# Merging nine stages of a graph-and-transformer kernel into two blocks, and moving one series of scatters forward

## The diff under test

Three things are changed. First, the second placing, the normalization of `x`, its projection to `support` and the sum over the first table become one block: the class `FirstLayer` adds its instructions to those of the second `place_edges` call. All 160 scatters of the first table stand in a row on GpSimd, the table is read back once (24 tiles, then the other 142), and the sum is unrolled over 166 tiles in place of two turns of 84. Second, in the first attention 20 scatters of the second table go ahead of the load of the first keys, 20 ahead of the load of the first queries, the other 120 ahead of the first nine `scale` steps, and none ahead of the last three. Third, the expert sums, the normalization, the up-projection and the edge MLP become one block, `combine_and_edges`: two node tiles are combined in each of the groups 0 to 4 of edges, the normalization lies in group 5, and two node tiles are turned and projected in each of the groups 6 to 10. The edge MLP's weights are loaded by two queues, and the gathered expert rows have a ring of 4 tiles.

```diff
-GE = 14
-GL = 6 * GE
-NS = -(-((E + NT * (TE - 1)) // TE) // GL) * GL
+NS = (E + NT * (TE - 1)) // TE
...
-                for kind, last in (("k", begin[1]), ("q", begin[5])):
+                if send is not None:
+                    table_d, rows, slots = send
+                def send_rows(a, b):
+                    for t in range(a, b):
+                        pool.indirect_dma_start(table_d, bass.IndirectOffsetOnAxis(ap=slots[:, t:t + 1], axis=0),
+                                                rows[:, t, :], None).then_inc(sent, 16)
+                first = 20 if send is not None else 0
+                for n, (kind, last) in enumerate((("k", begin[1]), ("q", begin[5]))):
+                    send_rows(first * n, first * (n + 1))
                     for r in range(RINGS):
                         pool.wait_ge(stored[r], stores_by(last, r))
...
-                if send is not None:
-                    table_d, rows, slots = send
-                    each = EC // len(norms)
-                    ends = [each * x for x in range(len(norms))] + [EC]
+                early_norms = len(norms) - 3
                 for x in range(len(norms)):
                     if send is not None:
-                        for t in range(ends[x], ends[x + 1]):
-                            pool.indirect_dma_start(table_d, bass.IndirectOffsetOnAxis(ap=slots[:, t:t + 1], axis=0),
-                                                    rows[:, t, :], None).then_inc(sent, 16)
+                        end = lambda n: 2 * first + (EC - 2 * first) * min(n, early_norms) // early_norms
+                        send_rows(end(x), end(x + 1))
                     scale(x)
                 pool.wait_ge(scaled, len(norms))
...
+                rest.take(ps, *more)
+                block.gpsimd(rest.gpsimd)
+                block.scalar(rest.scalar)
...
+    def sync(self, sp):
+        for n, h in enumerate((slice(0, NT // 2), slice(NT // 2, NT))):
+            sp.dma_start(self.acc[:, h, :], tiles_of(self.x_d)[:, h, :]).then_inc(self.x_in[n], 16)
+        sp.dma_start(self.w[:, :, :], self.w_d).then_inc(self.w_in, 16)
+        sp.dma_start(self.bias[:, :], self.bias_d.to_broadcast((TN, D))).then_inc(self.bias_in, 16)
+        for i in range(NT):
+            sp.wait_ge(self.p_out, i + 1)
+            sp.dma_start(tiles_of(self.support_d)[:, i, :], self.p[:, i % 2, :]).then_inc(self.stored[i % 2], 16)
+        sp.wait_ge(self.sent, 16 * EC)
+        for n, t in enumerate((slice(0, FIRST_EDGES), slice(FIRST_EDGES, NS))):
+            sp.dma_start(self.edges[:, t, :], self.table[:, t, :]).then_inc(self.edges_in[n], 16)
+    def gpsimd(self, pool):
+        for t in range(EC):
+            pool.indirect_dma_start(self.table_d, bass.IndirectOffsetOnAxis(ap=self.slots[:, t:t + 1], axis=0),
+                                    self.rows[:, t, :], None).then_inc(self.sent, 16)
+        ids = self.edges[:, :, :].bitcast(I32)
+        for st in self.stored:
+            pool.wait_ge(st, 16 * NT // 2)
+        for i in range(NS):
+            self.wait_edges(pool, i)
+            if i >= RING:
+                pool.wait_ge(self.summed, i - RING + 1)
+            pool.indirect_dma_start(self.got[:, i % RING, :], None, self.support_d,
+                                    bass.IndirectOffsetOnAxis(ap=ids[:, i, 0:1], axis=0)).then_inc(self.got_in[i % RING], 16)
...
+        for i in range(NS + 4):
+            if i < NS:
+                self.wait_edges(dve, i)
+                if i >= HOT:
+                    dve.wait_ge(self.summed, i - HOT + 1)
+                dve.tensor_scalar(self.hot[:, i % HOT, :], self.c.iota[:, 0:TN], self.edges[:, i, 1:2], self.edges[:, i, 2:3],
+                                  ALU.is_equal, ALU.mult).then_inc(self.hot_ready, 1)
+            t = i - 4
+            if t >= 0:
+                at = dve.value_load(self.tile_base[0:1, t:t + 1], min_val=0, max_val=NT - 1)
+                dve.wait_ge(self.summed, t + 1)
+                if t:
+                    dve.wait_ge(self.added, t)
+                dst = acc[:, bass.ds(at, 1), :].rearrange("p a b -> p (a b)")
+                dve.tensor_tensor(dst, dst, ps[0:TN, 4 + t % 4, :], ALU.add).then_inc(self.added, 1)
+        dve.wait_ge(self.added, NS)
...
+    AGGR, TURN = NT // 2, NT // 2 + 1
+    column = lambda k: slice(0, 128) if k == 0 else slice(128 + k - 1, 512, 3)
+    pair_of = lambda g, first: (2 * (g - first), 2 * (g - first) + 1) if first <= g < first + NT // 2 else ()
...
+                def turn_nodes(i):
+                    pe.wait_ge(normed, i + 1)
+                    if i >= 1:
+                        pe.wait_ge(up_out, i)
+                    for k in range(DC):
+                        ins = pe.transpose(pn[:, TN * k:TN * k + TN], y[:, i, column(k)], c.ident[0:TN, 0:TN])
+                    ins.then_inc(n_turned, 1)
+                def up_nodes(i):
+                    pe.wait_ge(n_copied, i + 1)
+                    for k in range(DC):
+                        ins = pe.matmul(pn[0:TN, 128 * k:128 * k + 128], n_t[:, i % 2, k, :], up[:, min(k, 1), :],
+                                        start=True, stop=True)
+                    ins.then_inc(up_sum, 1)
...
+                    nodes = pair_of(g, TURN)
                     if g < GROUPS:
-                        if g >= 2:
-                            pe.wait_ge(copied, g - 1)
-                        pe.transpose(ps[0:G1E * 8, 6 + g % 2, 0:TE], attr[:, g * G1E:(g + 1) * G1E, :]
-                                     .rearrange("p t c -> p (t c)"), c.ident[:, :]).then_inc(turned, 1)
+                        if g >= 1:
+                            pe.wait_ge(copied, g)
+                        pe.transpose(pa, attr[:, g * G1E:(g + 1) * G1E, :].rearrange("p t c -> p (t c)"), c.ident[:, :])\
+                            .then_inc(turned, 1)
+                    if nodes:
+                        turn_nodes(nodes[0])
                     if 0 <= g - 1 < GROUPS:
                         one(g - 1)
+                    if nodes:
+                        up_nodes(nodes[0])
                     if 0 <= g - 2 < GROUPS:
                         two(g - 2)
+                    if nodes:
+                        turn_nodes(nodes[1])
                     if 0 <= g - 3 < GROUPS:
                         three(g - 3)
+                    if nodes:
+                        up_nodes(nodes[1])
...
+                def combine(g):
+                    pair = pair_of(g, 0)
+                    for k in range(2):
+                        for i in pair:
+                            if k == 0:
+                                dve.wait_ge(got_s[i % GOT], 32 * (i // GOT + 1))
+                            dve.scalar_tensor_tensor(acc[:, i, :], got[:, i % GOT, k, :], gate[:, k, i:i + 1], acc[:, i, :],
+                                                     ALU.mult, ALU.add).then_inc(added, 1)
+                        dve.wait_ge(added, 4 * g + 2 * k + 2)
+                    for i in pair:
+                        own.mark(dve.bn_stats(stats[:, i, :], acc[:, i, :]))
...
+                    if pair_of(g, 0):
+                        combine(g)
+                    if g == AGGR:
+                        own.join()
+                        for i in range(NT):
+                            own.mark(dve.bn_aggr(mv[:, i, :], stats[:, i, :]))
+                        own.join()
+                        dve.tensor_scalar(root[:, :], mv[:, :, 1], EPS, None, ALU.add).then_inc(var, 1)
...
+                        dve.wait_ge(rooted, 1)
+                        own.step(dve.reciprocal(root[:, :], root[:, :]))
+                        for i in range(NT):
+                            dve.tensor_scalar(y[:, i, :], acc[:, i, :], mv[:, i, 0:1], root[:, i:i + 1],
+                                              ALU.subtract, ALU.mult).then_inc(normed, 1)
...
-            s_t = s0("s0_t", [128, DC, N])
             with hold() as x_sb:
-                with nc.sbuf_tensor("rows0", [TN, EC, ROW], F32) as rows0, nc.sbuf_tensor("slots0", [TN, EC], I32) as slots0:
-                    send0 = (table0, rows0, slots0)
+                with ExitStack() as first:
+                    rows0 = first.enter_context(nc.sbuf_tensor("rows0", [TN, EC, ROW], F32))
+                    slots0 = first.enter_context(nc.sbuf_tensor("slots0", [TN, EC], I32))
                     place("src", "dst", table0, base0, rows0, slots0, NS, TE)
-                    place("dst", "src", table1, base1, rows1, slots1, NS1, 2 * TE, send=send0, columns=range(0, 36))
-                    with nc.sbuf_tensor("n0_t", [128, DC, N], F32) as n_t:
-                        normalize(nc, c, a["x"], targets=[(n_t, None, None)], send=send0, columns=range(36, 80))
-                        project_tokens(nc, c, n_t, DC, kview(a["L0_gnn_weight"]), support, send=send0, columns=range(80, 121))
-                    graph_sum0(nc, c, table0, base0, support, a["x"], a["L0_gnn_bias"], x_sb, send0, range(121, EC))
```

(134 more changed lines are left out.)

283 lines of the change are left out of this document (127 added, 156 removed).

## The program it belongs to

```python
edge_index = stack([src, dst])
x = x + L0_gnn(layernorm(x), edge_index, edge_weight)      # support = ln @ W; out[src] += support[dst] * edge_weight; + bias
x = x + L0_ffn(layernorm(x))                               # attention, then top-2 of 64 experts
#   y  = h @ w2 + b2 ; ys = y[ef, posc] * gate ; moe = ys.reshape(T, 2, H).sum(1)
x = x + L1_gnn(layernorm(x), edge_attr_4, edge_attr_8, edge_index)
#   x0, x1 = node features @ W_up0, W_up1
#   h = edge_attr_8; three times h = 1.679 * silu(h @ W / sqrt(n))   (8 -> 64 -> 64 -> 64), for each of 20000 edges
#   messages of h, x[sender] and edge_attr_4, summed by receiver
x = x + L1_ffn(layernorm(x))                               # three attentions and an MLP
```

## The kernel as it stood

| | before |
|---|---|
| median of 3 runs | 3831.18 us (3827.61 to 3833.74) |
| profiled execution, its own time | 3832.34 us |
| its span | 3830.6 us |
| mean granted TensorE clock | 0.907 |
| PE busy | 2985.5 us (78%) |
| DVE busy | 2146.5 us (56%) |
| ACT busy | 1609.9 us (42%) |
| POOL busy | 996.3 us (26%) |

### One profiled run, no edit

One profiled execution on the slowest core, in us unless ns is written; L12 is line 12 of the kernel. 1 busy time (PEld: TensorE's weight loads), 2 busy tenths in 40 slices (PEclk: granted clock), 3 DMA queues, 4 the chain that ended last, 5 costly groups with the idle time before them and its releaser, 6 DMA issues. The chain is left out here.

```text
span 3830.6 us, 46962 instructions
## 1 busy us (share of the span) xinstructions
PE 2985.5 (78%) x16238; PEld 2308.6 (60%) x16238; DVE 2146.5 (56%) x3614; ACT 1609.9 (42%) x3492; POOL 996.3 (26%) x967
## 2 busy tenths in 40 slices
PE   0035767999748991879999568887999889998797
PEld 0011217788545761457777457676888778887686
DVE  6114673688532112567777625773588746886443
ACT  0000004677413541534444324662477636775322
POOL 4776650366413432043333000000000000001220
PEclk9767988999868995989999769998999999999899
DMA  1125654433146982254443144413522034221222
GB/s 58 43 62 141 191 171 149 120 60 57 35 136 211 345 285 84 122 179 124 128 121 89 55 166 126 86 29 117 146 48 51 20 114 122 51 60 37 81 72 81
DMA packets 234092, 418.76 MB, mean 109 GB/s; under 512 B 48902, under 2 KB 146356, under 8 KB 229890
## 3 DMA queue, kind: packets, MB, share of 16 engines
q1 hardware_dynamic: 177490, 278.85, 24.4%
q0 software_dynamic: 56368, 136.93, 13.2%
HBM read 323.98 MB, written 95.49 MB: 110 GB/s over the span
## 5 line engine op out<-in xcount | busy, mean ns | idle before, releaser
L927 DVE TENSOR_TENSOR at_s<-at_pb,at_s 125x500 fp32r<-125x500 f32 (+1 forms) x864 | 482.3, 584 | 190.7 <-ACT at_s L840 190.2
L840 ACT ACTIVATE at_s<-at_pb 125x500 fp32r<-125x500 f32 (+1 forms) x864 | 447.8, 519 | 272.1 <-PE at_pb L757 269.4
L757 PE MATMUL at_pb<-ident,at_p 125*125 125x125 f32 x2880 | 478.0, 281 | 32.6 <-ACT at_p L855 14.8
L757 PEld LDWEIGHTS at_pb<-ident,at_p 125*125 125x125 f32 x2880 | 418.2, 190 | 128.4 <-DVE at_s L927 70.9
L774 PE MATMUL at_pb<-at_s,at_v 125*128 125x250 f32 x2880 | 483.4, 296 | 7.6 <-DVE t_t L939 3.9
L917 DVE TENSOR_REDUCE at_max<-at_pb 125x1 f32<-125x1250 f32 (+4 forms) x320 | 423.1, 1322 | 12.4 <-PE at_pb L742 7.7
L855 ACT ACTIVATE at_p<-at_pb,at_max 125x1250 f32<-125x1250 f32 (+4 forms) x320 | 382.7, 1196 | 30.0 <-DVE at_max L917 28.7
L774 PEld LDWEIGHTS at_pb<-at_s,at_v 125*128 125x128 f32 x2880 | 382.9, 191 | 14.3 <-DVE at_s L927 7.2
L1974 ACT ACTIVATE g_hot<-g_plain,g_edges 128x125 f32<-128x125 f32 x704 | 223.1, 388 | 253.3 <-PE g_pm L1958 241.9
L1346 PE MATMUL g_ps<-g_got,g_hot 128*125 128x512 f32 x336 | 181.1, 637 | 142.0 <-DMA g_got<-support,g_edges 108.9
L1921 POOL DMA_INDIRECT g_got<-nodes,g_edges x176 | 166.4, 945 | 442.6 <-DVE g_msg L2004 269.6
(11 more groups left out here) (276 smaller groups left out, 5376.2 us busy)
## 6 DMA issues: line engine op xcount, KB each, us to landing
w_ring<-in_L_ffn_w SPq DMA_DIRECT2D x128, 512.0 KB, 11.0
at_shared<-k_parts SPq DMA_DIRECT2D x64, 312.5 KB
ml_w<-in_mlp_w SPq DMA_DIRECT2D x64, 256.0 KB
k_parts<-at_shared SPq DMA_DIRECT2D x64, 250.0 KB, 3.3
q_parts<-at_shared SPq DMA_DIRECT2D x64, 250.0 KB, 3.1
h_edges<-em_both SPq DMA_DIRECT2D x11, 1024.0 KB, 3.8
g_h<-h_edges SPq DMA_DIRECT2D x11, 1024.0 KB, 6.6
at_shared<-q_parts SPq DMA_DIRECT2D x32, 312.5 KB
```

The costliest lines, as they stand in the source:

```text
L757: ins = pe.transpose(pturn[0:TN, g % 2, TN * (t % 4):TN * (t % 4) + TN], p[:, u % 2, TN * t:TN * t + TN], c.ident[0:TN, 0:TN])
L840: act.activation(p_hi[:, u // 2 % 2, 4 * n:4 * n + m, TN * (u % 2):TN * (u % 2) + TN], pturn[0:TN, g % 2, 0:TN * m].rearrange("p (a b) -> ...
L927: dve.tensor_tensor(p_lo[at], pturn[0:TN, g % 2, 0:TN * m].rearrange("p (a b) -> p a b", b=TN), p_hi[at].bitcast(F32), ALU.subtract).then_ ...
```

## Timing with the edit

Run time went down by 2.5%.

| | before | after |
|---|---|---|
| median, same chip (4 runs each) | 3829.47 us | 3736.28 us (3732.09 to 3738.34) |
| ratio, with 95% interval | | 0.9754 [0.9737, 0.9771] |
| span of the profiled execution | 3830.6 us | 3730.3 us |
| mean granted TensorE clock | 0.907 | 0.909 |

The kernel became 93 us faster, 2.5%. Its work is the same: the busy times of the page after differ from before's by less than 11 us on each engine.

A forecast was written before the change was run, and what follows sets the result against it. GpSimd was taken to bound the kernel up to the end of the first sum. Savings of 36 + 18 + 56 = 110 us, less a few for longer chains of waits, gave 3725 us, range 3700 to 3755.

The forecast's parts named there:

- First layer: Up to the end of the first sum: scatters without barriers, no hole in the sum, two tiles fewer; saves 36 us.
- the row of scatters: First table on GpSimd: 160 scatters at 1.49 us make 238, about 5 more for slow ones; last out 18 us earlier.
- Attention's end: First attention: with no scatters ahead of the last division, it starts near 1012 us instead of 1030.00; saves 18 us.
- 40 scatters: First attention: the 40 early scatters fill GpSimd's waits for the first keys and queries; no separate size given.
- Expert sums to edge MLP: Expert sums to the load behind the edge MLP: 10 + 91 + 33 = 134 us instead of 191; saves about 56.
- The first transpose: Edge MLP's start: can begin some 10 us after the block's start, once the edges and weights are in.
- The growth of the groups: 11 edge groups: about 2 us each with combining, 5 for the square root, 4 to 4.5 each with node tiles; 33 in all.
- The deduction for longer chains of waits: Whole kernel: a few us taken off the summed saving of 110 us.
- The feared way to a slower kernel: First-sum gathers slip from 1.25 to 1.95 us, interleaved groups stall on one node bank: about 3845 us; chance of slower 0.03.

## Review

### Why the prediction held, and which sizes were off

The kernel went from 3829.5 to 3736.3 us, and the cause is that waits at the boundaries of stages and behind queued scatters were taken out; no engine's busy time changed by more than 11 us. Half of the gain lies between the expert sums and the second message passing. There the engines had stood for 30 us between the last projected node and the first transpose of the edge MLP, waiting for stores to land, for two meetings of all engines and for the loads of the edge table and weights. To set the runs beside each other, each kernel's time is divided by that of the kernel before on the same chip. With the five stages put back the kernel's ratio to the one before rose from 0.9754 to 0.9870, 44 us. With one block in which the node work runs ahead of the edge groups, on four PSUM banks, it was 0.9770: one block without any overlap between nodes and groups already gives most of it, and by the traces of the stretch 44 of 53 us (195.9 us with five stages, 151.9 without overlap, 142.7 with it; the five stages of the kernel before took 191.0, so the split is good to some 5 us). No run separates what the second queue for the weights and the ring of 4 tiles give. The rest of the gain is the first layer, 30 us, and the scatters of the first attention, 14 us, each measured by undoing it alone.

Point by point, with the forecast of each step:

- **First layer, forecast 36 us, measured 29.5** in the traces (the store behind the first sum at 554.0 and 524.5 us). The mechanism held: scatters without barriers in between, no second start of the sum (12.8 us) and two tiles fewer; the gathers kept their 1.25 us. The term that was mis-sized is the row of scatters. The forecast gave 160 scatters 238 us at 1.49 each and 5 us for slow ones, so that the last was out 18 us earlier; it was out 7.2 us earlier. The first to the last start are 252.7 us apart, 15.8 over 159 pitches of 1.49. Of these 9.7 are four pauses, behind the scatters at 112.28, 174.04, 234.20 and 294.33 us, and 2.2 are scatters of 1.43 to 1.71 us in place of 1.19 while VectorE normalized the nodes and added the bias; both terms were left out. The rest, 3.8, lies beside the placing, where 5 was reckoned. Before, the three barriers held up the row for 12.0 us, and that went; but the row before shows only two pauses (4.1 us), so 5.6 us of pauses came in their place. The first gather then followed the last scatter after 4.70 us in place of 10.00, and so came 12.5 us earlier, where about 20 was reckoned.
- **Attention's end, forecast 18 us, measured 15.6** in the traces and 14 by the run with the scatters put back. The last division started 18.5 us behind VectorE's last sum before and 2.8 after, since the inverses of the softmax sums must still come in from DRAM; that remainder had been left out. The forecast also let 40 scatters fill GpSimd's waits for the first keys and queries. With them back among the divisions VectorE's last sum came at 980.60 in place of 980.83 us, so they cost the attention nothing, and they gained it nothing up to there.
- **Expert sums to edge MLP, forecast 134 us for the stretch, measured 142.7.** The saving was 48 us where 56 was forecast. The first transpose was reckoned 10 us after the block's start and came at 15.4, because the weights' loads shared the DMA engines with the gathers; in a kernel whose gathers wait for the weights it came at 10.8. That term was too small.

  The growth of the groups was 36.4 us where the forecast wrote 33, and here its addition was at fault and not its terms: five groups with sums at 2 us, 5 for the square root and five groups with nodes at 4 to 4.5 make 35 to 37.5. Measured against the 7.2 us that a group took before, the groups with sums and the start cost 9.5 us, the one with the normalization 4.6, those with node tiles 22.1, and the end 0.2.

  Within these parts it was spread otherwise than thought. Of the groups with node tiles the first took 15.2 us from start to start, since it waits for the normalization, and the next four 10.7 each, less than the 11.2 to 11.7 reckoned. Of those in which VectorE combines, the fourth took 8.7 us and the fifth 14.4, where about 9 each was meant. VectorE has the expert sums of a group ahead of the subtraction that frees ScalarE's output tile, and in them it stands 5.9 us for gathered rows: GpSimd had issued no gather for 6.17 us up to 1412.39, since the ring of 4 tiles was full. The wait is seen at ScalarE, which was idle for 9.49 us ahead of one activation, and then at TensorE. TensorE had stood for 3.91 us when it went on, its granted clock from 1434 to 1441 us was 0.53, and eight matmuls took 6.85 us that took 3.75 before the wait.

```profile
1412.39 1.20 POOL L1727 DMA_INDIRECT cb_got<-y_moe,cb_ids  x1 [6.17 <-DVE x_sb L1816]
...
1421.62 3.75 PE L1757 MATMUL em_ps<-em_h,em_w 128*128 128x512 f32 x8
...
1423.54 0.60 ACT L1906 ACTIVATE em_h<-em_ps 128x512 f32<-128x512 f32 x1 [0.26 <-PE em_ps L1757]
...
1433.63 0.60 ACT L1906 ACTIVATE em_h<-em_ps 128x512 f32<-128x512 f32 x1 [9.49 <-DVE em_both L1844]
...
1434.37 6.85 PE L1757 MATMUL em_ps<-em_h,em_w 128*128 128x512 f32 x8 [3.91 <-ACT em_h L1906]
```

- **The deduction for longer chains of waits** was small: 110 us by the sum, 106 forecast, 93 measured between the medians. The three savings came out 6.5, 2.4 and 8 us smaller, 17 in all; by its own terms, added up rightly, the forecast's sum was 106 to 109. The two profiled executions lie 100 us apart; some 5 us of that were won between the attention and the expert sums, where the program is unchanged, and their cause was not sought.
- **The feared way to a slower kernel**, gathers slipping to 1.95 us in the unrolled sum and groups stalled on the one bank for nodes, did not come. The bank was no danger as long as edge groups fill its waits: ten nodes on it without groups in between took 45.0 us, ten nodes on four banks 16.6, and inside the groups a pair of nodes added 3.5 us. The gathers kept 1.25 us throughout the sum.

The weights' delay fits what the Trainium skill says on the page "DMA: Bandwidth & Descriptors", section "Queues, rings and completion order": each DMA engine takes its queues in turn and finishes a packet before it changes, so small loads share the engines with whatever other queues hold. This trace agrees that they share them: from 1400 to 1409 us the DMA engines are busy for 0.95 of the time, 77.6% with GpSimd's queue and 17.5% with the two that carry the weights. That an engine changes over between packets no run here shows.

### What to carry to other kernels

Look for windows of the timeline in which no engine computes, and ask for each what its ends wait for; here one block in place of five stages, whose longest such window was 30 us, was worth more than the overlap of the work inside it (44 us of the stretch for the block, 9 for the interleaving). Interleaved work also hides a shortage: the same ten node tiles took 45 us on one bank alone and cost 3.5 us a pair among other work. When work is put ahead of a fixed end, such as the last division here, the place of the last pieces is what counts; here the place of the first ones changed the time up to that end by at most about 1 us. And a hole at a barrier can cover another wait: of the 12 us for which three barriers had held up the scatters, 5.6 came back as pauses that the row had not shown before. When a ring of buffers is filled by one engine and emptied by another, look who waits behind the emptying: here ScalarE and TensorE did, and TensorE went on at a granted clock of 0.53.

### What the runs showed of the hardware

GpSimd's row of indirect scatters pauses at regular distances: after, behind the 39th, 78th, 117th and 156th, which start at 112.28, 174.04, 234.20 and 294.33 us. The idle time there is 3.92 us the first time and about 2.3 from then on, in place of 0.30. Before, the scatters behind the 36th, 80th and 121st waited at barriers, and the pauses of the row came behind the 75th and the 119th, each 39 scatters behind such a wait. In the five other kernels with the 160 scatters in one row the idle times lie behind the same four scatters: 2.61 to 3.48 us the first time and 2.27 to 2.35 from then on. The trace names no releaser, and no run here looked for the cause. Two lines of the timeline after, with the pause between them:

```profile
234.20 1.19 POOL L1246 DMA_INDIRECT table<-rows,slots  x1 [0.30 <-issue]
237.67 1.19 POOL L1246 DMA_INDIRECT table<-rows,slots  x1 [2.28 <-issue]
```

The same scatter takes 1.43 us while VectorE normalizes from SBUF to SBUF, and 1.50 while it adds two operands that both lie in SBUF, in place of 1.19 us alone; two lines of each engine in the same timeline:

```profile
98.81 5.96 DVE L1328 TENSOR_SCALAR ln_y<-x_sb,ln_mv,ln_root 125x512 f32<-125x512 f32 x10
...
101.38 1.43 POOL L1246 DMA_INDIRECT table<-rows,slots  x1 [0.30 <-issue]
...
104.80 6.11 DVE L1333 TENSOR_TENSOR x_sb<-x_sb,g_bias 125x512 f32<-125x512 f32 x10
...
108.67 1.50 POOL L1246 DMA_INDIRECT table<-rows,slots  x1 [0.31 <-issue]
```

The Trainium skill, page "SBUF — State Buffer", section "Who interferes with whom", has VectorE and GpSimd share one pair of SBUF ports, taken by tensor_scalar in its two-port mode and, for reads, by operations with two inputs in SBUF. That the scatters are slower beside both operations agrees with it; whether tensor_scalar ran in its two-port mode no row says. The section also infers that the making of descriptors needs the pair's write side, which an operation with two inputs leaves free. Here the scatter beside such an operation was the slower of the two, 1.50 us, and the measurement decides. A scatter lost 0.24 us beside the one and 0.31 beside the other.
